# Other orders of the same instructions at the heads of five stages

## The edit

Only orders change; the number of instructions on each engine stays as it was, and no DMA moves.

In `capacity_mixture`: ScalarE's exponential with its two table loads goes from behind the high part of unit 2 to behind that of unit 5, and `x_hi` from between silu 4 and high part 4 to behind high part 3. On VectorE the subtraction of the row maximum is no longer made in two halves within `choose` but once, behind the masks; product 2 goes into the second `choose`, ahead of the masks; the weights go behind everything that TensorE's gathering waits for, and `weigh` gets a wait of its own for their parts (`wparted`).

In `attention`: on ScalarE the load of the exponential's table goes from the first exponential to just behind the norm's root; in mha the high parts go ahead of the swap of k, and the split of v's weights falls behind both. On VectorE the low parts go ahead of the rotation of k. On TensorE the transposes of the second half go ahead of the projection of k, in mha alone.

```diff
@@ attention, tensor, slot @@
             if static and i == 0 and n == -2:
-                norm.turns(pe, 1)
+                if prior.turned_first:
+                    norm.turns(pe, 1)
                 norm.wait_parts(pe, 1)
@@ attention, tensor, head @@
         st.joined(pe)
+        if not prior.turned_first:
+            norm.turns(pe, 1)
         rope_unit(0, 0, 1)
@@ attention, scalar, head @@
             act.preload_act_table(ACT.Sqrt)
             swap_halves(0, 0, 0)
             norm.root(act, 1)
+            act.preload_act_table(ACT.Exp)
+            swap_halves(0, 0, 1)
+            norm.parts_scalar(act, 1)
         else:
             norm.root(act, 1)
+            act.preload_act_table(ACT.Exp)
             swap_halves(0, 0, 0)
-        swap_halves(0, 0, 1)
+            norm.parts_scalar(act, 1)
+            swap_halves(0, 0, 1)
         if PAIRED:
             value_weights_high(0, 0)
-        norm.parts_scalar(act, 1)
@@ attention, vector, head @@
         rotate(0, 0, 0)
+        norm.parts_vector(dve, 1)
         rotate(0, 0, 1)
-        norm.parts_vector(dve, 1)
@@ capacity_mixture, tensor, weigh @@
             wait(pe, c["sloted"], m, i, BODY)
+            if isinstance(i, int) and i == m == 0:
+                pe.wait_ge(c["wparted"].sem, 1)
@@ capacity_mixture, scalar, head @@
             shared_silu(n)
-            if n == 4:
+            shared_high(n)
+            if n == 3:
                 norm.wait_xn(act)
                 act.activation(x_hi[:, :, :], g.xn[:, :, :], ACT.Copy).then_inc(c["xpart"].sem, 1)
-            shared_high(n)
-            if n == 2:
-                act.wait_ge(c["peak"].sem, 1)
-                act.activation(wrest[:, :, :], wrest[:, :, :], ACT.Exp).then_inc(c["expd"].sem, 1)
-                act.preload_act_table(ACT.Silu)
+        act.wait_ge(c["peak"].sem, 1)
+        act.activation(wrest[:, :, :], wrest[:, :, :], ACT.Exp).then_inc(c["expd"].sem, 1)
+        act.preload_act_table(ACT.Silu)
@@ capacity_mixture, vector, choose and what follows @@
             link(op)
-            op = dve.tensor_tensor(wrest[:, cut, :], score[:, cut, 0:NE1],
-                                   top[:, cut, 0:1].broadcast_to([P, HT, NE1]), ALU.subtract)
             if s == 1:
-                op.then_inc(c["peak"].sem, 1)
+                shared_product(2)
             link(dve.memset(top[:, cut, TOP1:], SENTINEL))
...
         count_ahead(HT + 1, NT)
-        shared_product(2)
+        dve.tensor_tensor(wrest[:, :, :], score[:, :, 0:NE1], top[:, :, 0:1].broadcast_to([P, NT, NE1]),
+                          ALU.subtract).then_inc(c["peak"].sem, 1)
         shared_product(3)
...
+        shared_product(4)
+
+        def weights():
+            dve.wait_ge(c["expd"].sem, 1)
...
+        picks(0, 0)
+        shared_product(5)
         pairs(0, 0, 0)
         pairs(0, 0, 1)
-        picks(0, 0)
+        rest_of_tokens()
+        weights()
         split_weights()
-        rest_of_tokens()
```

More of the change, by code:

```diff
@@ L1515, in capacity_mixture @@
         ("places", 0), ("sparts", 0), ("routed", 0), ("sinner", 0), ("ssilu", 0), ("sprod", 0), ("shigh", 0), ("slow", 0),
-        ("sw_high", 0), ("sw_low", 0), ("xpart", 0), ("xrest", 0),
+        ("sw_high", 0), ("sw_low", 0), ("xpart", 0), ("xrest", 0), ("wparted", 0),
         ("gu_first", 0), ("gu_second", 0), ("gu_third", 0), ("gu_fourth", 0),
@@ L1948, in _ @@
         link(dve.tensor_tensor(place[:, :, :], place[:, :, :], maskb[:, :, :], ALU.mult))
-        dve.wait_ge(c["expd"].sem, 1)
-        link(dve.reduce_sum(sums[:, :], wrest[:, :, :], axis=AX.X))
-        link(dve.reciprocal(sums[:, :], sums[:, :]))
         shared_product(4)
[L1954 to L1958, removed]
+        def weights():
+            dve.wait_ge(c["expd"].sem, 1)
+            link(dve.reduce_sum(sums[:, :], wrest[:, :, :], axis=AX.X))
+            link(dve.reciprocal(sums[:, :], sums[:, :]))
+            link(dve.scalar_tensor_tensor(wrest[:, :, :], left[:, :, 0:NE1], FLOOR / 2, wrest[:, :, :],
+                                          ALU.is_lt, ALU.mult))
+            link(dve.tensor_tensor(wrest[:, :, :], wrest[:, :, :],
+                                   sums[:, :].unsqueeze(2).broadcast_to([P, NT, NE1]), ALU.mult))
         def split_weights():
@@ L1967, in split_weights @@
             link(dve.tensor_tensor(wrest[:, :, :], wrest[:, :, :], wpart[:, :, :], ALU.subtract))
-            link(dve.tensor_copy(wparts[:, :, :, 2], wrest[:, :, :]))
+            dve.tensor_copy(wparts[:, :, :, 2], wrest[:, :, :]).then_inc(c["wparted"].sem, 1)
         def rest_of_tokens():
```

## The computation

```python
x = x + selective_scan(layernorm(x))       # scan
x = x + moe_a(layernorm(x))                # mix_a: 16 experts, 8 chosen, sigmoid router, 2 shared
x = x + attention_mqa(layernorm(x))        # mqa: 16 heads, one k and v for all
x = x + moe_a(layernorm(x))                # mix_b
x = x + attention_gqa(x)                   # gqa: 16 heads, 4 k and v
x = x + moe_capacity(x)                    # cap_a: 64 experts, 6 chosen, capacity 32, shared SwiGLU
x = x + attention_window(x)                # mha: 16 heads with a k and v each, window 128
x = x + moe_capacity(x)                    # cap_b
# attention: q, k rotated (x*cos + swapped_halves*sin), softmax(q k / sqrt(128)) v, output projection
# moe_capacity: weights = softmax(router logits), the 6 largest; the place of a token in its expert
#   is the number of earlier tokens that chose it; places from 32 on are dropped;
#   y = sum over chosen of weight * (silu(x Wg) * (x Wu)) Wd, plus the same form without routing
```

## Baseline

| | |
|---|---|
| time, median of 3 runs | 1830.96 us (1826.38 to 1831.93) |
| the profiled execution: its own time | 1826.19 us |
| the profiled execution: its span | 1824.3 us |
| mean granted clock of TensorE over the span | 0.975 of full speed |
| busy: PE, DVE, ACT, POOL | 91%, 73%, 55%, 36% |

### Profiler output for the unedited kernel

How to read it: one execution, slowest core, us unless ns; L and a number is a source line. 1 busy time by engine, 2 the same in 40 slices (tenths; PEclk the granted TensorE clock), 3 DMA queues, 4 the chain that set the end, 5 groups by cost and what they waited for, 6 DMA issues and landing times.

```text
span 1824.3 us, 34290 instructions
## 1 busy us (share of the span) xinstructions
PE 1656.0 (91%) x10911; PEld 1335.9 (73%) x10912; DVE 1331.1 (73%) x2842; ACT 1009.8 (55%) x2163; POOL 656.8 (36%) x604
## 2 busy tenths in 40 slices
PE   3877999899999999989999989899799999999998
PEld 1223888677777978777777779777588888887776
DVE  7997777778876577678778756665688888857664
ACT  4655543578786454348778744311588788744111
POOL 1664420266664042016566540100355555421000
PEclk8998999999999999999999999999899999999999
DMA  1000210000000122000000033398100010043695
GB/s 64 1 1 24 81 61 1 13 18 20 20 12 9 45 82 67 1 13 24 21 17 23 4 119 103 101 257 244 45 29 29 27 31 23 0 127 96 187 258 150
DMA packets 34895, 111.51 MB, mean 61 GB/s; under 512 B 4992, under 2 KB 18544, under 8 KB 27888
## 3 DMA queue, kind: packets, MB, share of 16 engines
q1 hardware_dynamic: 32424, 92.96, 16.8%
q10 hardware_dynamic: 2376, 17.30, 3.5%
HBM read 109.19 MB, written 1.05 MB: 60 GB/s over the span
## 4 chain that ended last, share of the span: by engine, by line
PE 65%; DVE 20%; ACT 8%; issue 6%; ACTq 1%; DMA 0%; DVEq 0%; POOL 0%; SPq 0%; POOLq 0%
PE banks L1046 8%; PE banks L1022 4%; PE banks L1762 4%; PE banks L1698 3%; PE banks L1001 3%; PE banks L594 3%; PE banks L596 3%; PE banks L595 3%; PE banks L1002 2%; PE banks L1003 2%; PE banks L953 2%; PE banks L1060 2%; PE banks L955 2%; PE banks L954 2%; PE banks L1061 2%
## 5 line engine op out<-in xcount | busy, mean ns | idle before, releaser
L1475 POOL TENSOR_TENSOR xn<-xn 128x512 f32<-128x512 f32 x132 | 171.4, 1299 | 247.5 <-DVE xn L1359 247.5
L1461 POOL TENSOR_SCALAR prob<-prob,recip 128x256 f32<-128x256 f32 (+2 forms) x256 | 228.5, 907 | 68.9 <-DVE recip L1343 68.8
L1230 ACT ACTIVATE prob<-banks,peak 128x256 f32<-128x256 f32 (+3 forms) x384 | 190.3, 501 | 107.7 <-DVE peak L1334 97.5
L1046 PE MATMUL banks<-pt,v 128*128 128x256 f32 (+3 forms) x768 | 203.2, 407 | 6.9 <-ACT pt L1165 6.9
L1046 PEld LDWEIGHTS banks<-pt,v 128*128 128x128 f32 x768 | 143.6, 189 | 73.5 <-issue 33.0
L1334 DVE TENSOR_REDUCE peak<-banks 128x1 f32<-128x256 f32 (+3 forms) x384 | 161.4, 448 | 16.6 <-PE banks L1005 15.2
L1001 PE MATMUL banks<-k_hi,q_hi 128*128 128x256 f32 (+2 forms) x384 | 152.2, 396 | 22.7 <-DVE k_lo L1350 22.4
L1446 POOL TENSOR_TENSOR wq_lo<-wq,wq_hi 128x256 fp32r<-128x256 f32 x48 | 35.7, 743 | 326.2 <-ACT wq_hi L1180 326.2
L1022 PE MATMUL banks<-ident,prob 128*128 128x128 f32 x864 | 140.6, 279 | 3.2 <-DVE pt L1163 3.2
L1359 DVE TENSOR_TENSOR xn<-xn,ropes 128x512 f32<-128x512 f32 x138 | 123.9, 898 | 0.0
L1002 PE MATMUL banks<-k_lo,q_hi 128*128 128x256 f32 (+2 forms) x384 | 120.4, 314 | 0.0
(11 more groups left out here) (255 smaller groups left out, 4988.2 us busy)
## 6 DMA issues: line engine op xcount, KB each, us to landing
wgu<-in_w_gu SPq DMA_DIRECT2D x32, 1408.0 KB, 15.0
wd<-in_w_d ACTq DMA_DIRECT2D x24, 704.0 KB
raw<-in_w SPq DMA_DIRECT2D x36, 384.0 KB, 3.1
wd<-in_w_d SPq DMA_DIRECT2D x8, 704.0 KB
wkv<-in_mha_kv SPq DMA_DIRECT2D x16, 256.0 KB, 2.6
wq<-in_mqa_q SPq DMA_DIRECT2D x16, 128.0 KB, 2.0
wo<-in_mqa_o SPq DMA_DIRECT2D x16, 128.0 KB, 2.1
wq<-in_gqa_q SPq DMA_DIRECT2D x16, 128.0 KB, 2.0
```

Source lines behind the costliest of these rows:

```text
L1046: last = pe.matmul(o_bank[:, x * P:to], v[:, s, x, at:at + P], pt[:, s, x, first:first + to - x * P], start=(j == 0), stop=(j == NQ - 1))
L1230: last = act.activation(prob[:, s, cols[t]:cols[t] + n], s_bank[gi][:, psum_col[t]:psum_col[t] + n], ACT.Exp, bias=peak[:, s, t:t + 1], ac ...
L1461: last = pool.tensor_scalar(part, part, recip[:, s, t:t + 1], None, ALU.mult)
L1475: pool.tensor_tensor(cosed_at(i, m, r), cosed_at(i, m, r), swap[:, r % 2, :], ALU.add) \
```

## Measured

The kernel now needs 0.83% less time.

The changed kernel takes 1814.48 us, the median of 6 runs (1812.50 to 1820.63); the kernel before takes 1830.29 beside it (6 runs, 1826.38 to 1831.93). The ratio is 0.9917, 95% interval 0.9905 to 0.9929: 0.8% faster, clear of the noise. The forecast was 1815.0.

The account below looks back on a forecast made before the run. TensorE carries most of the chain, which leaves it at the heads for ScalarE and VectorE. Gains 4.4 + 5.1 + 1.8 + 1.8 + 0.6 = 13.7 from 1826.19 give 1812.5; with 2.5 added, 1815 us, range 1808 to 1823.

Parts of the forecast that it names:

- Capacity heads (4.4 and 5.1): In the heads of cap_a and cap_b, TensorE's gathering starts 4.4 and 5.1 us sooner.
- the price of product 2's place: In the capacity heads, product 2 ahead of the masks makes them wait for GpSimd; the count starts 0.83 us later.
- Attention heads (1.8, 1.8, 0.6): The heads of mqa, gqa and mha get 1.8, 1.8 and 0.6 us shorter.
- the step to the low parts: In gqa, low parts ahead of k's rotation end at 810.05 instead of 811.9; TensorE goes on 1.88 us earlier.
- the forecast's own end point: In gqa, ScalarE's second swap for the second half starts near 814.4 instead of 816.21: 1.8 us.
- the split of v's weights: In mha, it goes from 1300.86 to 1301.9, and k's high part from 1305.04 to 1306.07, 1.03 us later.
- a mha head as long as before: A sign named in advance that the forecast is wrong; it expected mha's head 0.6 us shorter, between 0 and 1.9.
- 1 (half clock stays in the down-projections): A 1.2 GHz stretch falls into each down-projection, each losing 1.5 us: gain 10.7, time 1818; chance 0.15.
- 2 (products late): Capacity heads stay bound by products, silus 4 and 5 as late as before: gain 6.6 us, time 1822; chance 0.08.
- 3 (the attention heads give nothing): k's late rotation on GpSimd and ScalarE takes the attention gain back: gain 9.5 us, time 1819; chance 0.09.
- 5 (weights late): At the first group's `weigh`, weights come 18 us later than forecast: 20.3 us slower, time 1849; chance 0.03.
- 4 (a load holds ScalarE longer than its row): Work behind a table load waits 1.28 us more; mqa and gqa gain 0.6 each: 11.3 in all, 1817; chance 0.03.

Follow-up runs that it names:

- e1: The capacity change alone, with the three attention heads as in the kernel before: 1818.48 us, ratio to before 0.9927-0.9960.
- e3: The changed kernel, but in mha the high part of v's weights is made directly behind ScalarE's table load: 1814.42 us, ratio to before 0.9902-0.9945.
- e5: The changed kernel itself, timed a second time: 1816.92 us, ratio to before 0.9902-0.9939.
- e8: The changed kernel plus idle transposes of the identity in TensorE's waits in the attention heads: 1814.35 us, ratio to before 0.9906-0.9936.
- e2: The attention change alone, with the capacity heads as in the kernel before: 1826.05 us, ratio to before 0.9965-0.9993.
- e12: The attention change alone, capacity heads as in the kernel before, timed a second time: 1826.66 us, ratio to before 0.9972-1.0001.
- e11: The kernel before, unchanged, run and profiled again: 1829.12 us, ratio to before 0.9996-1.0021.
- e4: The changed kernel, but product 2 stands behind the masks and the count again, ahead of wrest's subtraction: 1812.99 us, ratio to before 0.9903-0.9934.
- e9: e1, but ScalarE's exponential and second table load are back ahead of silu 3: 1825.00 us, ratio to before 0.9974-1.0001.

## Looking back

### Why the prediction was right, step by step

**Capacity heads (4.4 and 5.1): right, in each step.** On before's clock (1.12 added) the changed rows give: masks done at 1139.2 (forecast 1139.2), count at 1140.0 (1140.07), down-projection at 1147.6 (1147.9), at 8.89, spread at 1156.3 (1156.7), weights 1159.5 (1159.9), `weigh` at 1160.4 (1160.9) without a wait. Five executions with this order (the changed kernel, e1, e3, e5, e8) give 4.73 to 4.77 and 5.52 to 5.57. cap_b of before was itself 0.4 to 0.75 shorter in three other executions (e2, e12, e11) than in the profiled one, mean over the four 0.40; so the change is worth 4.8 and 5.15. What the forecast didn't see is that the price of product 2's place was the whole wait of 1.56 (e4), not 0.83, and so could be had back.

The rule of the Trainium skill (Advanced Engine Details and Errata, VectorE Performance Modes) that two-port VectorE instructions and GpSimd block each other agrees with the masks' 1.20 against 0.29 here.

**Attention heads (1.8, 1.8, 0.6): the step to the low parts right, the terms mis-sized.** Means over executions: mqa 1.11 with the new order (seven without transposes) against 0.53 with the old (five, the profiled one being 0), gqa -0.46 against -0.75, mha -1.54 (five without e3's edit) against -0.78. So 0.6, 0.3 and -0.8, nearly nothing together, where 4.2 was forecast. In gqa the 1.83 was lost in parts that rows show. The second swap for the second half starts at 812.91, which is 814.55 on before's clock and 1.66 sooner than 816.21 (forecast 1.8), so the forecast's own end point is right. Behind it VectorE's sine ahead of the peaks took 1.38 beside a GpSimd sum (0.68 before):

```profile
814.75 1.38 DVE L1366 TENSOR_TENSOR xn<-xn,ropes 128x512 f32<-128x512 f32 x1
...
814.29 1.29 POOL L1482 TENSOR_TENSOR xn<-xn 128x512 f32<-128x512 f32 x1 [2.15 <-DVE xn L1366]
```

So the second scores start only 0.97 sooner, and the half-clock stretch behind their wait takes 1.3 more. The forecast stopped at the swap and put both at nothing: it had priced the clock for the down-projections alone. The stretch is not new, it moved: all five profiles with the old head have one behind the wait of 3.83, all seven with the new head and no transposes have one behind the wait of 3.2, and three of these seven have another behind the wait of 2.0.

In mha the forecast had the split of v's weights, and with it k's high part, 1.03 late. It was 2.97 late in the profiled execution and 1.4 in the mean (six executions with the change's place for the split against five with the old one), and the sine ahead of the peaks took 1.38 there too (0.68 before). The forecast named "a mha head as long as before" as a sign of being wrong, and this sign came: the head is 0.8 longer in the mean. e3 shows that the late split can be had back, for 1.3 to 2.1.

By the times, the attention change is worth 2.9 and 2.8, with intervals from 0 to 6; the heads' rows hold 0.1 of it. A half-clock stretch behind the end of mqa stood in four of five profiles with the old heads and in one of nine with the new, and cost 1.6 to 1.7 each time, which is 1.1 per execution in favour of the new head. Whether the new head's timing causes that, or chance, these profiles don't settle, and the rest of the 2.9 stays open too.

**The sum.** 10.5 (e1) and 2.9 (e2) make 13.4; 13.7 was forecast. The changed kernel's first timing gave 15.8 and its second 12.2 (e5). That 1814.48 lies so near 1815 is in part luck: by rows the attention heads gave 0.1 in the mean and not 4.2, 3.2 came from other places in the profiled execution, and the 1815 had 2.5 added to the sum, since the execution taken for it lay 4.8 below the median.

**The rivals.** 1 (half clock stays in the down-projections) is out by the windows; e9 shows it as it would have been. 2 (products late) is out: on before's clock silus 4 and 5 start at 1143.5 and 1146.2, 2.1 and 2.4 sooner than before; e9, with its wait at product 5, is what it would have been. 3 (the attention heads give nothing) is nearest to the rows, with the sine and the clock as further causes. 5 (weights late) is out, by 0.86. 4 (a load holds ScalarE longer than its row) is out: gqa's load ends at 805.27 and the swap starts at 805.29.

```profile
803.99 1.28 ACT L1293 ACT_TABLE_LOAD   x1
805.29 0.60 ACT L1200 ACTIVATE xn<-banks 64x512 f32<-64x512 f32 x1
```

### What to carry to other kernels

Where two engines' chains end at one consumer, take the late work out of both at once: with either move taken back, the heads' rows kept 1.2 or 2.3 here; with both, 10.3. When an instruction moves ahead of another, ask what it lets a third engine start: product 2 ahead of the masks cost 1.5 per head, 0.9 of it through a GpSimd subtraction that it let start. Follow the chain to the engine that bounds the stage: in gqa a gain of 1.7 on ScalarE was 1.0 at TensorE's next work, and a loss of 0.4 behind its half-clock stretch. A gain read from one profile must be set against a second profile of the same kernel, head by head.

### What the runs showed of the hardware

With equal waits (1.11 and 0.93), TensorE's matmuls behind them ran at 2.4 GHz in one execution and at 1.2 in another; such stretches cost 1.3 to 1.7 each. Over the 62 executions of the kernel before in the three sets, a lower mean clock went with a longer time (correlation -0.59). Idle transposes in the waits kept the clock at 1.00 through mqa's and gqa's heads, in both kernels that had them.

Two VectorE instructions took about as long as the GpSimd instruction beside them (1.27 and 1.29): the masks 1.20 instead of 0.29, the sine 1.38 instead of 0.68. A ScalarE instruction started 0.02 behind the end of a table load of 1.28.
